# Routing iterations that have no expert tile run the next group's first layer behind the scores

## The edit

TensorE and ScalarE get a loop of their own for iterations 0 to 9. TensorE's order there becomes: first layer of group it, ranks of group it-1, transposes of group it+1, scores of group it. Before, it was transposes of it, ranks of it-1, first layer of it, scores of it. ScalarE takes the transposed group it+1 directly behind the relu of group it. The first iterations of the two engines no longer wait for the constants, and that wait moves behind the new loop. VectorE and GpSimd keep their order. VectorE zeroes only columns 384 to 399 of the eight row buffers, which the row loads do not write, and the row loads no longer wait for it.

```diff
@@ sync
-            sp.wait_ge(rows_set, RING)
             for g in range(AHEAD):
                 load_rows(g)
@@ tensor
+            transpose_rows(0)
+            for it in range(COMPUTE):
+                router_hidden(it)
+                count(it - 1)
+                if it + 1 < COMPUTE:
+                    transpose_rows(it + 1)
+                router_scores(it)
             pe.wait_ge(consts_set, CONSTS)
-            for it in range(ITERATIONS + 1):
+            for it in range(COMPUTE, ITERATIONS + 1):
@@ vector
-                nc.vector.memset(row[s][:], 0.0).then_inc(rows_set, 1)
+                nc.vector.memset(row[s][:, :, XROW:ROW], 0.0).then_inc(rows_set, 1)
@@ scalar
+            take_xt(0)
+            for it in range(COMPUTE):
+                gap_exponentials(it - 1)
+                router_relu(it)
+                if it + 1 < COMPUTE:
+                    take_xt(it + 1)
             act.wait_ge(consts_set, CONSTS)
-            for it in range(ITERATIONS + 1):
+            copy_edge(0)
+            for it in range(COMPUTE, ITERATIONS + 1):
```

## The program it belongs to

```python
h = relu(einsum('bsd,hd->bsh', x, Wr1) + br1)          # router, first layer
score = einsum('bsd,ed->bse', h, Wr2) + br2            # router, 8 scores for each token
_, idx = top_k(score, 2)
w = softmax(where(mask_of(idx), score, -inf))
for e in range(8):
    mid = relu(einsum('bsd,fd->bsf', x, W1[e]) + b1[e])
    out = out + w[..., e:e+1] * (einsum('bsf,df->bsd', mid, W2[e]) + b2[e])
```

## Where the time went without the edit

| | before |
|---|---|
| time, median of 3 runs | 2125.47 us (2125.39 to 2127.91) |
| the profiled execution: its own time | 2127.24 us |
| the profiled execution: its span | 2125.5 us |
| PE busy | 1868.0 us, 88% |
| DVE, ACT, POOL busy | 68%, 60%, 54% |
| granted clock, mean | 0.934 |
| window 1175 to 1240: PE busy, granted clock | 45.24 of 65 us, 0.50 |
| window 1400 to 2000: PE busy, granted clock | 592.37 of 600 us, 1.00 |

### Its profile

The page is one execution under the profiler, slowest core; times in us unless marked ns, Lnnn a source line. Parts: engine busy times, 40 slices in busy tenths (PEclk is TensorE's granted clock), DMA queues, the critical chain, the costliest instruction groups (busy, mean ns, idle before and its releaser), DMA issues. The chain is left out here.

```text
span 2125.5 us, 54282 instructions
## 1 busy us (share of the span) xinstructions
PE 1868.0 (88%) x17949; PEld 1387.1 (65%) x17949; DVE 1442.9 (68%) x4460; ACT 1280.5 (60%) x2661; POOL 1138.5 (54%) x1069
## 2 busy tenths in 40 slices
PE   4978988998888999889895679999999999999990
PEld 3656766666666766666663457777777777767760
DVE  4768888888988889888884446555555655554430
ACT  4758888888888888888886234434444343433330
POOL 4335564645555465555532346666666666654442
PEclk8879999999999999999986569999999999999995
DMA  4575665665656565565642267888787878799877
GB/s 152 169 204 168 192 207 160 196 181 173 194 176 198 175 194 170 180 187 188 192 146 87 84 171 185 203 189 210 180 208 189 197 204 187 199 195 180 189 146 196
DMA packets 362727, 382.72 MB, mean 180 GB/s; under 512 B 144532, under 2 KB 326096, under 8 KB 358288
## 3 DMA queue, kind: packets, MB, share of 16 engines
q1 hardware_dynamic: 320912, 338.66, 55.1%
q0 software_dynamic: 41664, 42.12, 11.5%
HBM read 232.83 MB, written 135.46 MB: 173 GB/s over the span
## 5 line engine op out<-in xcount | busy, mean ns | idle before, releaser
L1885 ACT ACTIVATE mh<-mid_bank 128x512 bf16<-128x512 f32 x336 | 201.0, 598 | 467.8 <-PE mid_bank L1576 356.6
L1797 DVE SCALAR_TENSOR_TENSOR ml<-mid_bank,mh 128x512 bf16<-128x512 f32 x336 | 231.8, 690 | 347.6 <-ACT mh L1885 338.6
L859 DVE TENSOR_REDUCE row_max<-s_bank 98x2 f32<-98x392 f32 x768 | 394.7, 556 | 57.6 <-PE s_bank L635 55.4
L1056 ACT ACTIVATE probs<-t_bank 98x392 f32<-98x392 f32 x768 | 340.5, 500 | 110.7 <-PE t_bank L651 106.6
L1951 POOL DMA_INDIRECT sums<-y_out,tail x168 | 265.2, 1579 | 171.5 <-DVE y_out L1827 124.1
L1590 PE MATMUL y_bank<-wst,mh 128*128 128x192 bf16 x1344 | 330.0, 246 | 8.7 <-DVE y_out L1827 8.4
L1593 PE MATMUL y_bank<-wst,ml 128*128 128x192 bf16 x1344 | 330.1, 246 | 0.0
L1592 PE MATMUL y_bank<-wst,mh 128*128 128x192 bf16 x1344 | 329.8, 245 | 0.0
L635 PE MATMUL s_bank<-k_stack,q_stack 96*98 96x196 f16 x1536 | 235.7, 261 | 56.9 <-DVE row_max L859 43.2
L1232 POOL TENSOR_TENSOR x_lo<-x_buf,x_hi 128x588 f16<-128x588 f32 x128 | 170.7, 1346 | 178.6 <-DVE x_b L924 76.2
L651 PE MATMUL t_bank<-q_stack,k_stack 104*98 104x196 f16 x1536 | 227.5, 261 | 38.2 <-ACT probs L1056 34.8
(11 more groups left out here) (236 smaller groups left out, 4530.7 us busy)
## 6 DMA issues: line engine op xcount, KB each, us to landing
wst<-packed SPq DMA_DIRECT2D x56, 1584.0 KB
x_buf<-in_x_t SPq DMA_DIRECT2D x32, 1176.0 KB, 7.9
q_stack<-stack_parts SPq DMA_DIRECT2D x288, 98.0 KB, 2.5
k_stack<-stack_parts SPq DMA_DIRECT2D x288, 98.0 KB, 2.6
stack_parts<-qk_hi SPq DMA_DIRECT2D x32, 588.0 KB, 2.9
stack_parts<-qk_lo SPq DMA_DIRECT2D x32, 588.0 KB, 3.1
sums<-h_buf SPq DMA_DIRECT2D x32, 294.0 KB
h_in<-sums SPq DMA_DIRECT2D x32, 294.0 KB
```

Of the source, the lines that this page charges most:

```text
L859: nc.vector.reduce_max(row_max[st.odd][:, :, hh:hh + 1], s_bank[hh % 2][0:HALF, :, 0:TOKENS], AX.X).then_inc(max_ready, 1)
L1056: nc.scalar.activation(probs[st.odd][:, hh], t_bank[hh % 2][0:HALF, :, 0:TOKENS], ACT.Exp).then_inc(probs_ready, 1)
L1797: nc.vector.scalar_tensor_tensor(ml[n % MID][:], mid_bank[n % MID_PS][:], 0.0, mh[n % MID][:], ALU.max, ALU.subtract).then_inc(ml_ready, 1)
L1885: nc.scalar.activation(mh[n % MID][:], mid_bank[n % MID_PS][:], ACT.Relu).then_inc(mh_ready, 1)
```

## Forecast, written ahead of the run

The prediction took the start of the first tile, behind a chain of routing latencies, to bound the kernel. Its terms, 3.6 - 0.6 + 11.9 + 1 = 16 us saved, gave 2109.5 us, range 2105.5 to 2114.5.

## Measured

Run time stayed within half a per cent, down by 0.42%.

| | before | with the change |
|---|---|---|
| time, median of 10 runs | 2125.78 us (2120.97 to 2130.57) | 2117.69 us (2107.61 to 2122.19) |
| ratio to before | | 0.9958, interval 0.9941 to 0.9975 |
| profiled execution: own time, span | 2127.24, 2125.5 us | 2118.86, 2117.1 us |
| GpSimd's first instruction of the expert phase | 1170.32 | 1169.97 |
| first send, counted from there | 16.83 us | 12.54 us |

The kernel became 8.1 us faster, half of the forecast. The start of the first tile moved by 80.72 - 73.75 = 7.0 us against the start of the phase, and the end of the kernel moved with it (8.4 us between the two spans; 0.35 us of that are an earlier start of the phase, and 1.1 us lie among the tiles, their cause open).

A forecast was written before the change was run, and what follows sets the result against it.

The forecast's parts named there:

- the end moves with the start of the first tile: Expert tiles: TensorE is busy 592 of 600 us there, so the kernel's end shifts with the first tile's start, at 1251.04.
- the row loads would start 3.6 us earlier: Front of the routing: row loads no longer wait 3.6 us for zeroed buffers, so the first group starts earlier by that.
- putting the first group's ranks behind the next group's first layer would give back 0.6 us: Front, on TensorE: ranks stand behind 2.29 us of first layer instead of about 1.7 us of route, losing some 0.6 us.
- the pace of the groups: Routing iterations: GpSimd's sends, or TensorE level with them, set the pace; seven periods shorter by 1.7 us give 11.9 us.
- the first weights would collide less with the last sends: End of routing: first weights are chosen earlier, so their load collides less with the last sends, worth about 1 us.
- The rival by which TensorE stays at half clock for 40 us of tiles: First tiles: TensorE, idle longer before them, stays at half clock, costing some 36 us; ends near 2145 us; slower, chance 0.02.

## Looking back

### Why the prediction was right in direction and wrong in size

The main cause: with the change GpSimd's sends of one group follow those of the group before without a pause, and while they do, many of TensorE's completion signals reach the other engines 1 to 6 us late (up to 5.4 us in one trace of the changed kernel, up to 6.1 in a second). Of the 11.9 us that the shorter periods were to give, 2.8 us arrived (3.4 in the second trace); the kernel won 8.1 us (2125.78 to 2117.69) where 16 were forecast, outside the range of 2105.5 to 2114.5. About half of the 7.0 us by which the first tile moved are the early row loads' (3.4 us with them alone).

- That the end moves with the start of the first tile was right: first tile 7.0 us earlier against the start of the phase, span 8.4 us shorter, and TensorE busy 687 of 700 us from 1300 to 2000.
- That the row loads would start 3.6 us earlier was right. With this part alone the first send came 3.6 us and the first tile 3.4 us earlier.
- That putting the first group's ranks behind the next group's first layer would give back 0.6 us is not seen. Counted from the start of the phase, the first send came at 12.54 us with the whole change, in a second trace of the same kernel at 13.29 us, and at 13.23 us with the early loads alone. In the first of these the granted clock was 0.84 between 1175 and 1190 (0.50 before), with TensorE busy 10.55 of 15 us instead of 9.29, and the second first layer took 1.25 us instead of 2.29.
- The step that failed is the pace of the groups, put at the work of the busiest engine: "GpSimd's sends, or TensorE level with them, set the pace. Seven periods shorter by 1.7 us are worth 11.9 us." The seven periods took 46.1 us after 48.9, so 2.8 us were won. Four of them were 5.1 to 5.4 us, as forecast; three were 7.5, 8.3 and 9.7 us. The rows of work were right (with no send in flight TensorE's periods were 3.7 to 5.0 us, and the sends alone take 5.1 us a group), but the two were taken as independent, and they are not: in the three long periods GpSimd stood idle 2.5, 3.3 and 4.8 us for row numbers, which waited for TensorE's late signals.
- What shows it: in the changed kernel ScalarE and VectorE waited 37 us for signals of TensorE whose matmuls had ended up to 5.4 us before. The new order with the sends put off until group 8 was placed had no such wait before its first send. The old order with the sends made to run back to back had them up to 16.7 us long, though it has none in the kernel before, where GpSimd pauses 2 us after each group. With at most four sends in flight in the changed kernel, 2.4 us of them were left, and no signal was over 2.1 us late.
- Why pausing did not bring the rest: with each group's sends held back until those before had landed, the seven periods took 50.7 us, against 45.5 in the changed kernel on that chip. The wait for the landing, 1.5 us a group and once 5.5, cost more than the signals gave back. The first tile began level (74.4 us from the start of the phase, 74.3 without the wait) for another reason, told under the first weights. No run kept 5.1 us through all seven periods while TensorE routed.
- That the first weights would collide less with the last sends, worth 1 us, was wrong: from the end of the last of the eight groups' sends to the first tile there are 10.2 us before and 10.3 after. The choice of the expert moved forward with the sends, so both still meet: the load is issued 1.4 us before that end in the kernel before and 0.7 us before it with the change, and the first tile's transposed load can start 5.4 us behind it in both. With at most four sends in flight the weights were loaded 17 us ahead of that end, and the transposed load started 1.6 us behind it. So the meeting costs some 3.8 us (an estimate, 5.4 - 1.6), which neither kernel saves.
- The rival by which TensorE stays at half clock for 40 us of tiles did not come about: the first tile began at 1243.72, and the granted clock was 1.00 between 1250 and 1265. No row shows the 40 us.

What stays open is how the sends hold TensorE's signals. The runs show when it happens, not what the two share, nor whether GpSimd's issuing or the transfers in flight do it.

### What to carry to other kernels

When a change takes the pauses out of an engine that issues indirect transfers, look for waits on TensorE that end well behind the end of TensorE's row ("remote" in this profile) before counting on the new pace; the kernel before may already show them elsewhere. A period worked out from each engine's work alone is a floor, and here a chain that left 2 us of pause per group had been free of a cost that the tight one pays. Experiments that cross the two suspects (new order without sends, old order with sends back to back) settle such a question in two runs, where times of runs that scatter by 10 us would not. And ask what a load that the end of a phase sets off will meet: here it is issued among the last sends, and the first tile waits for both.

### What the runs showed of the hardware that was not expected

TensorE's completion signals can come late by several microseconds while indirect transfers of GpSimd run without a pause: up to 5.4 us in the changed kernel's trace, and 17 us behind the row's end in the old order with a backlog (six groups sent without a pause). With no send in flight, the receivers in the same order of work started at most 0.3 us behind TensorE's rows. Signals of ScalarE and VectorE in the same stretch were not late: the first layer at 1203.36 starts 0.06 us behind ScalarE's copy, which ends at 1203.30. Held signals can come out close together: with the change, VectorE's operation behind the counts and ScalarE's copy behind the transposes start at 1194.16 and 1194.24, though TensorE's rows for them end 0.66 us apart, at 1190.23 and 1190.89.

The kernel before had such waits too, among the tiles; the waits of its whole span:

```profile
ACT mh L1885 <- remote: 86.0, 32, 2.8
```

They stand there 32 times, 2.7 us each, and cost nothing that shows, since TensorE is busy 592 of 600 us from 1400 to 2000. One of them ends at 1456.27, 1.7 us behind TensorE's row and 0.9 us behind the end of eight indirect transfers in a row on GpSimd. Read ahead of the prediction, this line would have been the warning.

The load of the first tile's weights (1584 KB) goes with slow landings of sends. The queue's timeline has the load and the first transposed load, which waits for the last sends to land, with the change and, in the last two lines, with at most four sends in flight:

```profile
1232.75 0.01 SPq L1484 DMA_DIRECT2D wst<-packed  x1
1238.86 1.58 SPq L1492 DMA_TRANSPOSE xT<-slots  x1
...
1220.53 0.00 SPq L1484 DMA_DIRECT2D wst<-packed  x1
1239.53 1.58 SPq L1492 DMA_TRANSPOSE xT<-slots  x1
```

The last sends end at 1233.41 and 1237.93, so the transposed load starts 5.4 and 1.6 us behind them. In all six traces in which the weights were issued in the last 1.4 us of these sends it is 5.3 to 5.6 us; in the two in which they were issued 17 and 32 us before the end it is 1.6. The one landing of 5.5 us with at most four in flight was of the sends into which the weights were issued there; of the others one took 2.9 us and the rest 1.5. The Trainium skill, "DMA: Bandwidth & Descriptors", section "Queues, rings and completion order", says that each DMA engine takes turns between the queues that have work for it, a packet at a time. The trace agrees as far as the slow landing goes: the load and the sends are in different queues and were in flight together.
